# A token, attention and expert tower on one core: scores as products, column-grouped values, and expert products in plain fp32

## What was changed

The scores of a tile become products of 32-row groups: keys and queries are laid out as rows (value, square, high and low part, a penalty row for absent classes), a first product gives scores whose maximum VectorE takes, and the maxima are turned and fed back as query rows, so that a second product gives the arguments of the exponential with keys on partitions. Nothing is turned back. Values multiply into four column groups of 32, numerators and denominators apart. The chosen gates are 0.5 (1 + tanh(l - mean of the two)), which is the softmax of two. Expert products are plain fp32 on the weights as loaded; the second has rows on partitions, so a gate is one number per partition, b2 enters through a small product with the gates, and nothing is turned at the end. The class of every token has a buffer of its own and is loaded earlier.

```diff
-            def squares(unit):
...
-            def exps(unit):
...
+            def exps(i):
+                for g in range(PAIRS):
+                    n = i * PAIRS + g
+                    act.wait_ge(arg_done, n + 1)
+                    A(prob[:, i, g].rearrange("p s q -> p (s q)"), ps[:, BK_ARG + n % ARGS, 0:ROWS], ACT.Exp).then_inc(prob_ready, 1)
...
+            act.wait_ge(lead_ready, 1)
+            A(tanh[:], lead[:], ACT.Tanh).then_inc(tanh_ready, 1)
...
+            def maxima(i):
...
+                for k in (0, 1):
+                    dve.wait_ge(score_done, 2 * i + k + 1)
+                    V.tensor_reduce(neg_max[:, i, 2 * k:2 * k + 2],
+                                    ps[:, BK_SCORE + 2 * k:BK_SCORE + 2 * k + 2, 0:ROWS].rearrange("p g (m n) -> p g m n", m=2),
+                                    AX.X, ALU.max, negate=True).then_inc(negmax_ready, 1)
...
-            def low_half(e, f):
...
+            def add_expert(e):
+                for i in range(NT):
...
+                    V.scalar_tensor_tensor(out=acc[:, i], in0=ps[:, BK_DOWN[e % 2], tile_cols(i)], scalar=gate[:, i, e:e + 1],
+                                           in1=acc[:, i], op0=ALU.mult, op1=ALU.add).then_inc(acc_ready, 1)
...
+            def scores(i, k):
...
+                for g in (2 * k, 2 * k + 1):
+                    mm = M(ps[:, BK_SCORE + g, 0:ROWS], quer[group(g), tile_cols(i)],
+                           keys[group(g)].rearrange("p s m c -> p m s c"), start=True, stop=True)
+                mm.then_inc(score_done, 1)
...
+            def arguments(i, pairs):
...
+                    for s in range(STATES):
+                        mm = M(ps[:, BK_ARG + n % ARGS, s * P:(s + 1) * P], keys[group(g), s].rearrange("p m c -> p (m c)"),
+                               quer_m[group(g), tile_cols(i)], start=True, stop=True)
...
+            def values(i):
...
+                parts = ((0, 0, P),) if i == 0 else ((1, 0, P),) if i == 2 else ((0, 0, HALF), (1, HALF, P))
+                o = ps[:, BK_O[i % 2], 0:2 * P].rearrange("p (k q) -> p k q", k=2)
+                for b, a, z in parts:
+                    for k in range(2):
+                        for s in range(STATES):
+                            shared = v_den[:, b * STATES + s].rearrange("p m e -> p (m e)")
+                            for g in range(PAIRS):
+                                mm = M(o[group(g), k, a:z], shared if k else v_num[:, b, s, g], prob[:, i, g, s, a:z],
+                                       start=(s == 0), stop=(s == STATES - 1))
...
-            def up(e, f, rows=slice(0, ROWS)):
...
-                M(dst, w1_hi[:, e, c], hn_hi[:, rows], start=True, stop=False)
-                M(dst, w1_hi[:, e, c], hn_lo[:, rows], start=False, stop=False)
-                return M(dst, w1_lo[:, e, c], hn_hi[:, rows], start=False, stop=True)
...
-                M(dst, w2_hi[:, e, f], hid_hi[:, e % 2, f], start=(f == 0), stop=False)
-                M(dst, w2_hi[:, e, f], hid_lo[:, e % 2, f], start=False, stop=False)
-                M(dst, w2_lo[:, e, f], hid_hi[:, e % 2, f], start=False, stop=(f == FT - 1)).then_inc(down_done, 1)
...
+            def up(e):
...
+                for f in range(FT):
+                    c = slice(f * P, (f + 1) * P)
+                    dst = ps[:, f, 0:ROWS]
+                    pe.wait_ge(gelu_ready, gelus(e - 1, f))
+                    M(dst, w1_f[:, e, c], hn_t[:], start=True, stop=True).then_inc(up_done, 1)
...
+            def down(e):
...
                 for i in range(NT):
...
+                    for f in range(FT):
+                        mm = M(ps[:, BK_DOWN[e % 2], tile_cols(i)], hid[:, e % 2, f, tile_cols(i)], w2_f[:, e, f],
+                               start=(f == 0), stop=(f == FT - 1))
+                mm.then_inc(down_done, 1)
...
+            for e in range(3, E):
+                up(e)
+                down(e - 1)
+            down(E - 1)
```

More of the change, by code:

```diff
@@ L170, in build @@
-        rden = sb("rden", [P, NT, PAIRS, 2])
-        heads = sb("heads", [P, NT, PAIRS, 2, HD])
+        wk_rows = sb("wk_rows", [P, 2, PAIRS, GRP])
+        wq_rows = sb("wq_rows", [P, PAIRS, GRP])
+        wv_diag = sb("wv_diag", [P, D])
+        k_sq = sb("k_sq", [P, ROWS])
+        k_val = sb("k_val", [P, ROWS])
+        k_part = sb("k_part", [P, ROWS])
+        keys = sb("keys", [P, STATES, 2, SYM], F32R)
+        tab = sb("tab", [P, NT, 2, D], F32R)
+        k_high, q_high = (tab[:].rearrange("p t k d -> p (t k d)")[:, a:a + ROWS] for a in (0, ROWS))
@@ L501, in _, with base_rows @@
-            sum_up(E - 3)
+            def base_rows(i):
+                G.tensor_scalar(w_ln[:, i], h1[:, i], mv3[:, i, 0:1], rstd3[:, i, 0:1], ALU.subtract,
+                                ALU.mult).then_inc(wln_ready, 1)
+                pool.wait_ge(wln_ready, i + 1)
+                G.tensor_tensor(base[:, i], h1[:, i], w_ln[:, i], ALU.add).then_inc(base_ready, 1)
+            for i in range(NT):
+                roots(i)
+            for i in range(NT):
+                pool.wait_ge(rstd3_ready, 2 * i + 2)
+                base_rows(i)
@@ L552, in _ @@
-            for e in range(E):
-                high_w1(e)
-            act.wait_ge(negq_ready, 1)
-            squares(0)
-            squares(1)
+            A(warm[:], iota_part[:], ACT.Exp, scale=-1.0)
+            A(ident_r[:], ident[:], ACT.Copy).then_inc(identr_ready, 1)
+            act.wait_ge(kind_done, 1)
+            A(kind[:], ps[:, BK_CNT, 0:4], ACT.Copy).then_inc(kind_ready, 1)
+            act.wait_ge(x_in, 16)
+            A(x_b[:], x_i[:].rearrange("p b j -> p (b j)"), ACT.Copy).then_inc(xcast_ready, 1)
@@ L563, in _ @@
-            for unit in range(UNITS):
-                if unit + 2 < UNITS:
-                    squares(unit + 2)
-                if 3 <= unit < 3 + NT:
-                    residual_base(unit - 3)
-                exps(unit)
-                if unit >= 1:
-                    take(unit - 1)
-                if unit >= 4 and unit < 4 + EARLY_W2:
-                    high_w2(unit - 4)
-            take(UNITS - 1)
-            act.wait_ge(shifted_ready, 1)
-            nc.scalar.activation(e_exp[:], shifted[:], ACT.Exp).then_inc(gexp_ready, 1)
@@ new lines, in _, with first_gelu @@
+            weigh_values(0)
+            take_maxima(0)
+            weigh_values(1)
+            exps(0)
+            take_maxima(1)
+            for i in range(NT):
+                residual_base(i)
+            exps(1)
+            take_maxima(2)
+            exps(2)
+            A(warm2[:], iota_part[:], ACT.Gelu)
+            act.wait_ge(small_in, 16 * SMALL)
+            take_rows(0)
+            take_rows(1)
+            def first_gelu(i):
+                act.wait_ge(first_done, i + 1)
+                for f in range(FT):
+                    A(hid[:, 0, f, tile_cols(i)], ps[:, BK_FIRST + i, f * P:(f + 1) * P], ACT.Gelu,
+                      bias=b1_col[:, 0, f:f + 1]).then_inc(gelu_ready, 1)
@@ new lines, in _ @@
+            first_gelu(0)
+            first_gelu(1)
+            take_rows(2)
+            first_gelu(2)
+            act.wait_ge(lead_ready, 1)
+            A(tanh[:], lead[:], ACT.Tanh).then_inc(tanh_ready, 1)
+            for e in range(1, E):
+                for f in range(FT):
+                    k = e * FT + f
+                    act.wait_ge(up_done, k - FT + 1)
+                    if e >= 2:
+                        act.wait_ge(down_done, e - 1)
+                    A(hid[:, e % 2, f], ps[:, f, 0:ROWS], ACT.Gelu, bias=b1_col[:, e, f:f + 1]).then_inc(gelu_ready, 1)
@@ L910, in _ @@
-            take(UNITS - 1)
-            normalise_heads(2)
-            take_rows(1)
-            turn_heads(2)
-            split_rows(1)
+                V.tensor_tensor(logit[:, i], ps[:, BK_LOGIT, 0:E], br_row[:], ALU.add).then_inc(logit_ready, 1)
+            rest_of_rows()
+            maxima(0)
+            weights_of_classes()
+            residual_coefficients()
+            maxima(1)
+            class_ids()
+            maxima(2)
+            normalise(0)
+            residual(0)
+            normalise(1)
@@ new lines, in add_expert @@
+            def add_expert(e):
+                for i in range(NT):
+                    if e == 0:
+                        dve.wait_ge(start_ready, 1)
+                    else:
+                        dve.wait_ge(acc_ready, NT * (e - 1) + i + 1)
+                    dve.wait_ge(down_done, e + 1)
+                    V.scalar_tensor_tensor(out=acc[:, i], in0=ps[:, BK_DOWN[e % 2], tile_cols(i)], scalar=gate[:, i, e:e + 1],
+                                           in1=acc[:, i], op0=ALU.mult, op1=ALU.add).then_inc(acc_ready, 1)
@@ L1020, in _, with key_half @@
             M = nc.tensor.matmul
-            pe.wait_ge(total_ready, B)
+            def key_half(m):
+                return ps[:, BK_KEYS, 0:ROWS].rearrange("p (s m c) -> p m s c", s=STATES, m=2)[:, m]
             pe.wait_ge(ident_ready, 2)
```

(111 more changed lines are left out.)

1104 lines of the change are left out of this document (442 added, 662 removed).

## The computation

```python
def _L0_attn_ref(input1, Wq, Wk, Wv, Wm):          # H = 8 heads of d = 16
    xn = _layernorm(input1)
    xh = xn.reshape(B, T, H, d)
    Q = jnp.einsum('bthd,hd->bht', xh, Wq)         # one number per row and head
    K = jnp.einsum('bthd,hd->bht', xh, Wk)
    V = jnp.einsum('bthd,hde->bhte', xh, Wv)
    A = -(Q[:, :, :, None] - K[:, :, None, :]) ** 2
    P = jax.nn.softmax(A / d ** 0.5, axis=-1)
    O = jnp.einsum('bhts,bhse->bhte', P, V)
    return O.transpose(0, 2, 1, 3).reshape(B, T, E) @ Wm + input1
...
def _L0_ffn_ref(...):                              # 8 experts, the best 2 per row
    h = (x - mu) * jax.lax.rsqrt(var + LN_EPS) * ln_g + ln_b
    topk_vals, topk_idx = jax.lax.top_k(h @ w_r.T + b_r, 2)
    gates = jax.nn.softmax(topk_vals, axis=-1)
    hid = jax.nn.gelu(jnp.einsum('nd,edf->nef', hf, W1) + b1, approximate=False)
    expert_stack = jnp.einsum('nef,efd->ned', hid, W2) + b2
    ...                                            # the two chosen, weighed by gates
    return x + mixed
...
h = _L0_tok_ref(weight, x, end_ids)                # embedding, plus the vector of the next end token
h = h + _L0_attn_ref(_layernorm(h), ...)
h = h + _L0_ffn_ref(_layernorm(h), ...)
```

## Baseline

| | |
|---|---|
| three runs | 122.94 us median (121.88 to 122.96) |
| span of the profiled execution | 122.0 us, 1732 instructions |
| TensorE busy | 95.4 us (78%), 507 matmul records |
| VectorE busy | 89.6 us (73%) |
| ScalarE busy | 60.8 us (50%) |
| GpSimd busy | 61.1 us (50%) |
| chain that ended last | PE 49%, DVE 33%, issue 7%, ACT 3%, DMA 2%, POOL 2% |

### Its profile

One profiled execution on the slowest core, in us unless ns is written; L12 is line 12 of the kernel. 1 busy time (PEld: TensorE's weight loads), 2 busy tenths in 40 slices (PEclk: granted clock), 3 DMA queues, 4 the chain that ended last, 5 costly groups with the idle time before them and its releaser, 6 DMA issues.

```text
span 122.0 us, 1732 instructions
## 1 busy us (share of the span) xinstructions
PE 95.4 (78%) x507; PEld 87.2 (71%) x507; DVE 89.6 (73%) x222; ACT 60.8 (50%) x138; POOL 61.1 (50%) x90
## 2 busy tenths in 40 slices
PE   0083999697899668989799949995979799789940
PEld 0052759596899557978689849994968799779930
DVE  3769848869043797538799993598999987966860
ACT  0419304764999875200294523661636356307850
POOL 7926000009991740472449681599798679500000
PEclk9999999999999995555556995999999999999998
DMA  1599990000000000008000000000000000002772
GB/s 11 109 370 366 290 271 9 3 3 5 0 3 0 3 0 0 0 0 349 0 0 0 0 0 0 3 0 0 5 0 0 0 0 0 0 0 70 272 278 77
DMA packets 8169, 7.61 MB, mean 62 GB/s; under 512 B 1440, under 2 KB 6240, under 8 KB 8032
## 3 DMA queue, kind: packets, MB, share of 16 engines
q1 hardware_dynamic: 7440, 7.41, 19.1%
q10 hardware_dynamic: 720, 0.10, 0.5%
HBM read 5.40 MB, written 2.11 MB: 62 GB/s over the span
## 4 chain that ended last, share of the span: by engine, by line
PE 49%; DVE 33%; issue 7%; ACT 3%; DMA 2%; POOL 2%; DVEq 0%; POOLq 0%
DVE hid_lo L960 10%; PE ps L1291 6%; PE ps L1100 5%; PE ps L1123 5%; PE ps L1041 3%; PE ps L1206 3%; PE ps L1087 3%; PE ps L1207 3%; PE ps L1208 3%; DMA ends_i<-in_end_ids 2%; DVE hot L979 2%; PE ps L1120 2%; PE ps L1196 2%; PE ps L1195 2%; PE ps L1194 2%
## 5 line engine op out<-in xcount | busy, mean ns | idle before, releaser
L960 DVE TENSOR_TENSOR hid_lo<-w_f,hid_hi 128x384 fp32r<-128x384 f32 x32 | 27.4, 884 | 3.5 <-POOL hid_hi L495 3.5
L495 POOL TENSOR_SCALAR hid_hi<-w_f 128x384 fp32r<-128x384 f32 x32 | 22.5, 713 | 11.8 <-ACT w_f L598 11.5
L598 ACT ACTIVATE w_f<-ps,ffn_cols 128x384 f32<-128x384 f32 x32 | 18.3, 583 | 17.4 <-PE ps L1196 17.0
L1206 PE MATMUL ps<-hid_hi,w_hi 128*128 128x384 f32 x32 | 12.0, 375 | 4.0 <-issue 2.8
L1194 PE MATMUL ps<-hn_hi,w_hi 128*128 128x384 f32 (+2 forms) x35 | 13.3, 381 | 0.2 <-DVE hn_lo L863 0.2
L1196 PE MATMUL ps<-hn_hi,w_lo 128*128 128x384 f32 (+2 forms) x35 | 13.2, 377 | 0.0
L1195 PE MATMUL ps<-hn_lo,w_hi 128*128 128x384 f32 (+2 forms) x35 | 13.0, 373 | 0.0
L1100 PE MATMUL ps<-ident,ring 128*128 128x128 f32 x36 | 9.7, 400 | 4.3 <-ACT ring L541 4.1
L533 ACT ACTIVATE ring<-ps,neg_q 128x192 f32<-128x192 f32 x24 | 8.6, 418 | 8.2 <-PE ps L1087 8.2
L1207 PE MATMUL ps<-hid_lo,w_hi 128*128 128x384 f32 x32 | 11.4, 355 | 0.0
L1208 PE MATMUL ps<-hid_hi,w_lo 128*128 128x384 f32 x32 | 11.3, 352 | 0.0
(11 more groups left out here) (182 smaller groups left out, 215.2 us busy)
## 6 DMA issues: line engine op xcount, KB each, us to landing
w_f<-in_w SPq DMA_DIRECT2D x4, 512.0 KB, 6.9
w_f<-in_w SPq DMA_DIRECT2D x8, 256.0 KB, 6.9
out_y<-w_f SPq DMA_DIRECT2D x6, 256.0 KB, 2.5
ring<-cls_dram SPq DMA_DIRECT2D x1, 1024.0 KB, 4.6
out_y<-w_f SPq DMA_DIRECT2D x4, 128.0 KB, 2.4
wm_sb<-in_wm ACTq DMA_DIRECT2D x1, 64.0 KB, 2.5
emb<-in_weight SPq DMA_DIRECT2D x1, 32.0 KB, 2.8
ffn_cols<-in_ffn_columns ACTq DMA_DIRECT2D x1, 24.0 KB, 5.3
```

The source lines that it names most:

```text
L495: G.tensor_scalar(hid_hi[:, e % 2, f], hid[:, e % 2, f], 1.0, 0.0, ALU.mult, ALU.add).then_inc(hi_ready, 1)
L598: nc.scalar.activation(hid[:, e % 2, f], ps[:, n % 4, 0:ROWS], ACT.Gelu, bias=b1_col[:, e, f:f + 1]).then_inc(gelu_ready, 1)
L960: V.tensor_tensor(hid_lo[:, e % 2, f], hid[:, e % 2, f], hid_hi[:, e % 2, f].bitcast(F32), ALU.subtract).then_inc(lo_ready, 1)
L1206: M(dst, w2_hi[:, e, f], hid_hi[:, e % 2, f], start=(f == 0), stop=False)
```

## Timing with the edit

| | median | runs |
|---|---|---|
| kernel before | 122.41 us | 121.74 to 122.96 |
| kernel after | 115.02 us | 114.85 to 116.73 |

The account below looks back on a forecast made before the run. The prediction took TensorE alone to set the expert stage's pace once splitting was gone. Attention's end at 51 us, 48 us to the experts' end and a 14 us tail summed to 113 us, range 105 to 122.

Parts of the forecast that it names:

- the end of attention: Last attention output: near 51 us instead of 56.
- the way from there to the end of the experts: Last attention output to end of experts: shrinks from 51 to about 48 us, TensorE alone setting the pace.
- the tail: After the experts: 14 us instead of 15, without final transposed sums; 64 row products (7.78 us) and stores stay.
- the first term: Start to last attention output, setup included: 51 us of the sum.
- setup: Ahead of attention: grows, above all on GpSimd, bringing keys some 4 us later.
- 96 products in column groups: Attention values: 192 passes, 20 us if wholly serial at full clock, taken as 12 us with column groups overlapping.
- The feared 41 us for serial values at the low clock: Attention values: column groups run serially, 41 us instead of 12, alone giving about 126 us; slower overall 0.11.
- 5.3 us an expert: Expert stage: first and second product 2.6 us each on TensorE, hardly under 5.4 before, but with no starving.
- A slow stretch: Expert stage: a slow stretch of the clock, as from 45 to 62 us at 0.53, adds about 3 us.

## Looking back

### Why the prediction was right

The sum was 51 + 48 + 14 = 113 us: the end of attention, the way from there to the end of the experts, and the tail. The trace has 49.9, 49.5 and 13.8, a span of 113.1 us; the measured time, 115.0 us, also holds some 1.8 us outside the span, which the sum left out. The direction and the three terms were right. Inside the first term two sizes were not, and that they cancelled is luck: setup was put 4.4 us too low and attention, from first scores to last output, some 5.6 us too high (some 28 us forecast, 22.5 measured).

**The main cause.** The kernel went from 122.4 to 115.0 us because attention, from its first scores or keys to its last output, takes 22.5 us in place of 37.0. TensorE's work in that stretch fell from 31.4 to 16.8 us: the transposes of the probabilities, 9.7 us, are gone, and the values went from 14.5 to 6.7 us of busy time. ScalarE's fell from 23.5 to 12.1 us, where squares and copies are gone and the exponentials are twelve of 0.49 us. A run shows one part alone: without the overlap of the column groups 4.1 us come back. How the rest divides, and what share the clock has (the kernel before ran its last 10 us of attention at 0.50), no run separates. The expert stage gave 1.6 us, and the tail 1.1 us.

**Setup.** Keys were to come about 4 us later; scores started 8.4 us later (27.3 against 18.9 us). GpSimd worked through the row layout one operation after the other, 1.5 us each for two bases of 5 x 384 elements, 1.76 us for zeroing the wider one-hot buffer, and reached the inverse root, for which the variance was there at 9.0 us, at 15.25. With those operations on VectorE, where a basis takes 0.27 us, the scores started 5.8 us earlier and the kernel took 111.2 us. So 5.8 of the 8.4 us were GpSimd's order of work; the other 2.6 remain. The term had no row behind it and was sized at half of what it cost.

**Values.** 96 products in column groups were put at 12 us; they take 5.5. With the same products ordered so that neighbours share a group they take 9.6 us and the kernel 119.0 us. So the overlap is real and worth 4.1 us, but the larger error was to price a pass with 32 output columns like one with 128: one after the other it costs about 52 ns at the high clock over 128 moving columns, where a full pass costs 112. The feared 41 us for serial values at the low clock were never near: in that order the first tile's 48 passes took 4.5 us there, so 192 of them would take some 18 us, an estimate from this row.

**Expert stage.** 5.3 us an expert was forecast, 5.26 measured (2.58 us for the first product, 2.68 for the second), with TensorE busy 10.00 of 10 us. The 5.4 us of the kernel before stood in the forecast without a row; its trace has 5.4 on average. That TensorE had starved before is shown by the kernel before without low halves of the hidden rows: 108.5 us, 13.6 less, of which the missing products explain 5.6. But taking the splitting away swaps a wait for work. A plain fp32 expert costs TensorE 5.26 us, a split one of 25 products at 0.175 us only 4.4, an estimate, and with the waits it took 5.4. This is where the expected gain of lighter VectorE (89.6 to 52.7 us) and GpSimd (61.1 to 23.9 us) went: TensorE took the stage over at almost the old pace. Putting only the first product back to three fp32r products cut an expert to 4.78 us, 3.4 us over seven. With weight halves made ahead of attention only 1.1 to 1.4 us of it were left, since GpSimd's subtractions held VectorE up by 2.9 us; with the halves made mostly inside the expert stage, on the kernel with its setup moved, all of it came (111.2 to 107.9 us).

**Clock.** A slow stretch was to add about 3 us. The first product of expert 1 takes 5.13 us instead of 2.58, with the granted clock at 0.50 from 54 to 60 us, behind gaps in which TensorE waited for norms and gelus. With these gaps filled by products that nobody reads, on the kernel with its setup moved, the same passes took 2.74 in place of 5.49 us. On the kernel that also had the split product, the filling took the time from 107.9 to 105.7 us.

### What to carry to other kernels

When a change takes work off one engine, price the next engine's own work at once: plain fp32 removed the halving, but its two slow passes cost TensorE more than three split products over the same 384 columns (0.645 against 0.53 us: 2.58 us for four, and 3 x 0.176), and the stage stayed near its old length. Look at setup that moves to GpSimd in the order in which it is issued, and try operations with few partitions and long rows on VectorE, where two of them took 0.27 us instead of 1.5. Halving for split products is worth it where it fills idle time and costs where it meets VectorE; where TensorE has short gaps before a dense stage, filling them can be worth more than the work it adds (2.1 us here), while the same at the start of the kernel cost 1.1 us.

### What was not expected of the hardware

- The granted clock reads 1.00 from the start until its first recorded change, but in the kernel with its setup moved passes over 384 columns at 14 us took 0.64 us each, the lower speed, and passes of that width took 0.32 us there once extra products had kept TensorE busy before. Read the clock before its first change from the durations.
- 128-row, 32-column passes cost half of a full pass even without a neighbour in another group (2.5 us for 48 at the high clock), and 30 ns each with one (1.45 us for 48).
- GpSimd subtractions of 128 x 512 stretched small VectorE operations beside them that read and wrote SBUF: one of 32 elements a partition from 0.19 to 1.17 us, a cast of 8 from 0.17 to 1.24 us, ending with the subtraction. Maxima over 768 elements read from PSUM took 1.82 us with or without them.
- 32 products with 64 bf16 columns each took 3.5 to 3.7 us with TensorE mostly at either clock; what bounds them was not tried.
